# Smaller batches for the last level's norm, two groups in a place, one of them ahead of the tanh

**Profile.** The page is one execution under the profiler, slowest core; times in us unless marked ns, Lnnn a source line. Parts: engine busy times, 40 slices in busy tenths (PEclk is TensorE's granted clock), DMA queues, the critical chain, the costliest instruction groups (busy, mean ns, idle before and its releaser), DMA issues. The chain is left out here.

```text
span 2432.3 us, 28668 instructions
## 1 busy us (share of the span) xinstructions
PE 2204.3 (91%) x8302; PEld 1194.5 (49%) x8302; DVE 2003.0 (82%) x3988; ACT 1665.4 (68%) x2549; POOL 1369.9 (56%) x1237
## 2 busy tenths in 40 slices
PE   5888999989999999999998989979999999988991
PEld 3444555545555555555554545544545545544440
DVE  4666789978899999999998888868787787789992
ACT  4566787877887888888887878755445445456662
POOL 4878888878861444444443332227627637457656
PEclk8999999999999999999999999989999999999995
DMA  4223445535454444444443333233323333353321
GB/s 140 80 88 128 158 146 181 169 129 165 155 162 135 157 144 153 152 156 155 156 155 139 134 139 135 106 121 96 87 81 106 87 88 111 93 163 107 93 73 43
DMA packets 220717, 307.94 MB, mean 127 GB/s; under 512 B 29476, under 2 KB 157210, under 8 KB 220306
## 3 DMA queue, kind: packets, MB, share of 16 engines
q1 hardware_dynamic: 187842, 255.66, 31.0%
q0 software_dynamic: 31360, 50.38, 8.3%
q10 hardware_dynamic: 1360, 0.07, 0.0%
HBM read 126.92 MB, written 180.36 MB: 126 GB/s over the span
## 5 line engine op out<-in xcount | busy, mean ns | idle before, releaser
L813 PE MATMUL pU<-hT,whT 128*128 128x512 f32 x1608 | 763.7, 609 | 70.4 <-ACT zS L1180 60.0
L813 PEld LDWEIGHTS pU<-hT,whT 128*128 128x128 f32 x1608 | 290.0, 193 | 378.0 <-issue 319.7
L1180 ACT ACTIVATE rS<-pU,brz 128x1024 f32<-128x1024 f32 (+2 forms) x309 | 289.1, 936 | 169.1 <-PE pU L1151 93.3
L1180 ACT ACTIVATE zS<-pU,brz 128x1024 f32<-128x1024 f32 (+2 forms) x309 | 286.4, 927 | 42.0 <-PE pU L813 27.4
L1559 DVE SCALAR_TENSOR_TENSOR rS<-pU,b,rS 128x1024 f32<-128x1024 f32 x183 | 233.3, 1275 | 61.9 <-ACT rS L1180 33.0
L626 POOL TENSOR_SCALAR rsP<-agP 128x16 f32<-128x16 f32 (+1 forms) x49 | 44.5, 907 | 412.5 <-DVE agP L1541 365.5
L813 PE MATMUL pU<-x1T,whT 128*128 128x512 f32 x588 | 272.5, 593 | 0.0
L1476 ACT ACTIVATE rS<-rS,b 128x512 f32<-128x512 f32 (+1 forms) x126 | 90.2, 715 | 238.9 <-DVE rS L1961 193.4
L1575 DVE TENSOR_TENSOR dS<-dS,zS 128x1024 f32<-128x1024 f32 x183 | 223.0, 1218 | 22.4 <-ACT zS L1180 7.6
L1568 DVE TENSOR_TENSOR dS<-hT,rS 128x1024 f32<-128x1024 f32 x134 | 163.4, 1219 | 94.6 <-ACT rS L1193 93.9
L1193 ACT ACTIVATE rS<-rS,b 128x1024 f32<-128x1024 f32 x183 | 209.3, 1144 | 40.8 <-DVE rS L1559 39.3
(11 more groups left out here) (238 smaller groups left out, 4452.7 us busy)
## 6 DMA issues: line engine op xcount, KB each, us to landing
tx<-stg SPq DMA_DIRECT2D x147, 512.0 KB, 2.8
xr<-in_x_dram SPq DMA_DIRECT2D x49, 512.0 KB, 3.7
tx<-xn SPq DMA_DIRECT2D x49, 512.0 KB, 3.0
xf<-tx SPq DMA_DIRECT2D x36, 512.0 KB, 4.6
out_dram<-vO SPq DMA_DIRECT2D x36, 512.0 KB, 5.5
tx<-stg SPq DMA_DIRECT2D x72, 256.0 KB, 2.2
xr<-tx SPq DMA_DIRECT2D x26, 256.0 KB, 2.8
xd_d<-hE SPq DMA_DIRECT2D x12, 512.0 KB, 5.6
```

The lines of the kernel that those rows point to most:

```text
L813: ins = nc.tensor.matmul(to[:, b * 512:(b + 1) * 512], whT[:, c * P:(c + 1) * P], h[:, b * 512:(b + 1) * 512], start=True, stop=True)
L1180: return nc.scalar.activation(to, of, ACT.Sigmoid, bias=bias)
```

**Old kernel.**

- median of 3 runs: 2434.63 us
- profiled execution, its time: 2434.22 us
- its span in the trace: 2432.3 us
- PE busy: 2204.3 us (91%)
- DVE busy: 2003.0 us (82%)
- ACT busy: 1665.4 us (68%)
- POOL busy: 1369.9 us (56%)
- DMA queue q1, share of 16 engines: 31.0%
- DMA queue q0 (indirect), share of 16 engines: 8.3%

**Task.**

```python
x = _layernorm(x + _L0_gnn_ref(x, edge_index, ...), axis=-1)

x0 = x
for l in range(4):
    m = x @ weight[l]
    agg = segment_sum(m[src], dst, num_segments=n_nodes)
    gi = agg @ w_ih.T + b_ih
    gh = x @ w_hh.T + b_hh
    r = sigmoid(i_r + h_r)
    z = sigmoid(i_z + h_z)
    n = tanh(i_n + r * h_n)
    x = (1.0 - z) * n + z * x

gnn = x + x0
out = _layernorm(x0 + gnn, axis=-1)
```

**Patch.** The batches of the last level go from 5, 5, 5, 5, 3, 2 groups to 5, 4, 4, 3, 3, 2, 2, 1, 1. A place now takes up to two groups (or units) instead of one. The first of the two is normed between the reset gate and the tanh of the step, the second where the norm was before, after the update gate. So steps with a norm are followed by steps with none. The means and variances get a second buffer, and the aggregation of a batch waits for the last use of the buffer two batches back instead of the square root of the batch before. By the new lists group 16 of the last level (step 117) is normed in the step of group 21 (step 122), and groups 21 and 22, 23 and 24 after the last step; before, group 16 was normed in the step of group 23, group 17 in the last step and groups 18 to 24 after it.

```diff
--- before.py
+++ after.py
@@ -260,7 +260,7 @@
         eps_G, rstd_G, nmr_G = sem("eps_ready_G"), sem("rstd_ready_G"), sem("nmr_ready_G")
 
         BE = []
-        for l, sizes in ((None, [4, 4, 4, 5, 5, 4]), (LEVELS - 1, [5, 5, 5, 5, 3, 2])):
+        for l, sizes in ((None, [4, 4, 4, 5, 5, 4]), (LEVELS - 1, [5, 4, 4, 3, 3, 2, 2, 1, 1])):
             first = 0
             for n in sizes:
                 BE.append([AT[l, k] for k in range(first, first + n)])
@@ -271,9 +271,12 @@
         NORMED = {}
         for batch in BE:
             for q in batch:
-                NORMED[max([batch[-1] + 3] + [p + 1 for p in NORMED])] = q
+                at = max([batch[-1] + 3] + list(NORMED))
+                if len(NORMED.get(at, [])) == 2:
+                    at += 1
+                NORMED[at] = NORMED.get(at, []) + [q]
         stE_ = sb("stE", [P, BLOCKS, 6])
-        agE = sb("agE", [P, BLOCKS, 2])
+        agE = [sb(f"agE{i}", [P, BLOCKS, 2]) for i in range(2)]
         sdE = sb("sdE", [P, BLOCKS])
         rsE = [sb(f"rsE{i}", [P, BLOCKS]) for i in range(2)]
         nmE = [sb(f"nmE{i}", [P, BLOCKS]) for i in range(2)]
@@ -604,8 +607,9 @@
                     sp.wait_ge(ee_ready, n + 1)
                     sp.dma_start(edge_rows(tx[m + 1], N, p * JE, blocks_e(p)),
                                  stE[n % 2][:, 0:blocks_e(p), :]).then_inc(st_edge[n % 2], 16)
-                if ORDER[NORMED.get(q - 1, -1)][0] is None:
-                    store_unit(NORMED[q - 1])
+                for p in NORMED.get(q - 1, []):
+                    if ORDER[p][0] is None:
+                        store_unit(p)
 
             for a in range(3):
                 sp.wait_ge(st_out[a], 16 * ((KEPT + 2 - a) // 3))
@@ -1453,7 +1457,7 @@
                 if k:
                     act.wait_ge(rsE_ready, k)
                 n = batch_blocks(k)
-                nc.scalar.activation(sdE[:, 0:n], agE[:, 0:n, 1], ACT.Sqrt).then_inc(sdE_ready, 1)
+                nc.scalar.activation(sdE[:, 0:n], agE[k % 2][:, 0:n, 1], ACT.Sqrt).then_inc(sdE_ready, 1)
 
             def last_norm(q):
                 k, j0 = in_batch(q)
@@ -1469,6 +1473,8 @@
                 act.wait_ge(r_filled, DENSE + q + 1)
                 act.wait_ge(h_ready, DENSE + max(q - 1, 0))
                 sigmoid(rE[a][:, 0:w], U[0][:, a * 512:a * 512 + w], brz[:, 0:1]).then_inc(r_ready, 1)
+                for p in NORMED.get(q, [])[:1]:
+                    last_norm(p)
                 if l is None:
                     act.wait_ge(t_ready, DENSE + q + 1)
                 else:
@@ -1483,14 +1489,15 @@
                 for k in range(len(BE)):
                     if q == BE[k][-1] + 2:
                         deviations(k)
-                if q in NORMED:
-                    last_norm(NORMED[q])
+                for p in NORMED.get(q, [])[1:]:
+                    last_norm(p)
             for at in sorted(NORMED):
                 if at >= len(ORDER):
-                    for k in range(len(BE)):
-                        if NORMED[at] == BE[k][0] and BE[k][-1] + 2 >= len(ORDER):
-                            deviations(k)
-                    last_norm(NORMED[at])
+                    for p in NORMED[at]:
+                        for k in range(len(BE)):
+                            if p == BE[k][0] and BE[k][-1] + 2 >= len(ORDER):
+                                deviations(k)
+                        last_norm(p)
 
         @block.vector
         def _(dve):
@@ -1923,14 +1930,14 @@
                     return
                 ins.then_inc(statsE_ready, 1)
                 dve.wait_ge(statsE_ready, k + 1)
-                if k:
-                    dve.wait_ge(sdE_ready, k)
-                n = batch_blocks(k)
+                if k >= 2:
+                    dve.wait_ge(nmE_ready, k - 1)
+                n, ag = batch_blocks(k), agE[k % 2]
                 for j in range(n):
-                    ins = V.bn_aggr(agE[:, j, :], stE_[:, j, :])
+                    ins = V.bn_aggr(ag[:, j, :], stE_[:, j, :])
                 ins.then_inc(varE_ready, 1)
                 dve.wait_ge(varE_ready, k + 1)
-                V.tensor_scalar(agE[:, 0:n, 1], agE[:, 0:n, 1], EPS, None, ALU.add).then_inc(epsE_ready, 1)
+                V.tensor_scalar(ag[:, 0:n, 1], ag[:, 0:n, 1], EPS, None, ALU.add).then_inc(epsE_ready, 1)
 
             def last_scale(k):
                 n = batch_blocks(k)
@@ -1941,11 +1948,11 @@
                 rs, of = rsE[k % 2][:, 0:n], sdE[:, 0:n]
                 chain(V.reciprocal(rs, of))
                 chain(V.tensor_tensor(of, rs, rs, ALU.mult))
-                chain(V.tensor_tensor(of, of, agE[:, 0:n, 1], ALU.mult))
+                chain(V.tensor_tensor(of, of, agE[k % 2][:, 0:n, 1], ALU.mult))
                 chain(V.tensor_scalar(of, of, -0.5, 1.5, ALU.mult, ALU.add))
                 V.tensor_tensor(rs, rs, of, ALU.mult).then_inc(rsE_ready, 1)
                 dve.wait_ge(rsE_ready, k + 1)
-                V.scalar_tensor_tensor(out=nmE[k % 2][:, 0:n], in0=agE[:, 0:n, 0], scalar=-1.0, in1=rsE[k % 2][:, 0:n],
+                V.scalar_tensor_tensor(out=nmE[k % 2][:, 0:n], in0=agE[k % 2][:, 0:n, 0], scalar=-1.0, in1=rsE[k % 2][:, 0:n],
                                        op0=ALU.mult, op1=ALU.mult).then_inc(nmE_ready, 1)
 
             scan(0)
```

**Forecast.** GpSimd's indirect stores were taken to bound the end: issue ending near 2403, plus 1.7 for batches and 1 for node units, gives about 2405.5, -17.4 us with an unchanged tail, so 2417 us, range 2411 to 2424.

**Outcome.** New time over old: 0.9919, so faster.

With the change the kernel takes 2415.48 us (median of 4 runs, 2415.15 to 2416.14) against 2434.89 us (4 runs, 2434.26 to 2435.79) for the kernel before on the same chip: ratio 0.9919, 95% interval 0.9904 to 0.9935, so 19.4 us less. The profiled execution has a span of 2414.3 us against 2432.3: 18.0 less.

The account below looks back on a forecast made before the run.

Parts of the forecast that it names:

- What set the end: On GpSimd, 98 indirect stores at 1.287 us each set the end, with 22 us lost waiting for norms.
- Which group binds: Last level: group 16, normed in group 21's step, out at about 2359.2; 34 blocks then take 43.8 us.
- 2.7 for steps grown longer: Steps before group 21: +1.7 us for the batches and +1 us for norms in node-unit steps.
- The price of the batches: Batch steps before group 21: five at 2.6 us instead of three at 3.8, 13.0 against 11.3, +1.7 us.
- The step that missed: the units: Steps of node units: the gap ahead of the tanh is shorter, so the norm there costs +1 us in all.
- The other side: Edge steps: two extra batches at 3.8 us, ten steps delayed 1.64 each, about 24 us, ending about 2439; slower 0.03.

**Why the prediction was right.**

**What set the end.** The prediction said that GpSimd's 98 indirect stores set the end, at 1.287 us each, and that they idled for norms that came late. That is the main cause: the kernel got 19.4 us faster because GpSimd, which still issues all 98 stores, hardly waits for a norm any more. The time between the start of the first store and the end of the last fell from 147.87 to 130.21 us, its extra idle time from 21.7 to 1.4 us, and what follows the last store is 9.42 us in both. Two runs bear it out. With one store per group, 25 instead of 98, the kernel before took 2410.5 us, less than the changed kernel with all stores. And with half of its stores left out it still had 15 in a row to issue behind the last step, and ended at 2415.5 us. The steps themselves are hardly shorter: from the first reset gate of the edge phase, the part of the kernel that takes the edge rows through the four levels, to the last it is 743.3 us before and 741.4 after.

**Which group binds.** It said that group 16, normed between the reset gate and the tanh of group 21's step, would be the last that GpSimd waits for, out at about 2359.2 plus 2.7 for steps grown longer. The trace has the only long wait just there: the norm ends at 2359.20 and the store starts at 2360.01. It then gave 34 x 1.287 = 43.8 us for the stores left; they took 44.9, since three take 1.4 to 1.5 us while the steps run. Last store ended: 2405.5 forecast (the terms as written add up to 2405.7), 2404.88 measured.

That this figure came out within a microsecond is in part luck. The norm of group 16 ended 2.7 us sooner than forecast, as the step started 2.25 us sooner (below) and the wait for the scales was 0.88 us instead of 1.3. Against that, the sum left out the 0.81 us from the end of the norm to the start of its store, and the 34 stores took 1.1 us more than their price.

Group 16 also binds by little. Its wait is 1.4 us beyond the usual pause, and all other stores go out back to back from the first, at 2274.67, which follows the gathers on GpSimd without a wait. Group 21, the first normed after the last step, has its norm done near 2385.7 and its first store out at 2387.18, some 0.7 us after it could have gone. So norms that come earlier still could bring this kernel 1.4 us at most; what is left is the number of the stores, their price and when the first of them starts.

**The price of the batches.** It put a smaller batch at 2.6 us where a batch of five had been 3.8. The 3.8 is the batch step alone; the step behind it was 0.5 us shorter than a plain one, which the sum left out. Counted over its step and the next, against two steps of 6.03, the old batch costs 9.78 + 5.53 - 12.06 = 3.25 us; the new ones cost 2.46 (five groups), 2.27 (four) and 2.11 (three). The extra 1.2 us that five against three batches cost by this up to group 21 is near the 1.7 forecast. With the sizes of before and the new places a batch of five costs 2.5 us as well, so most of the saving per batch is that no norm stands between the two table loads, and little is its size.

**The step that missed: the units.** It charged +1 us for the norm ahead of the tanh in the steps of node units. The edge phase instead reaches the last level 1.1 us sooner: steps 96 and 97, which no longer hold a norm after the update gate, take 4.30 and 4.56 us instead of 4.84 and 4.97, and the batch step 98 behind them 8.89 instead of 9.47. The other unit steps with a norm ahead of the tanh change by 0.14 us or less. The last batch of units (the half tiles of nodes), whose batch step is the second of the last level, saves another 0.8 us (9.69 + 5.53 before, 8.16 + 6.23 after). This is why group 21's step starts 0.7 us sooner from the start of the edge phase, and not 2.7 later; the dense phase, 1.2 us longer in this execution, hides part of it.

**The other side.** The strongest way to a slower kernel that it named was that the norm ahead of the tanh delays its step by its whole 1.64 us. It does not: behind a batch of five, two of the three steps that hold one stay at 6.02 and 6.03 us, and only the first goes from 5.53 to 6.27, as it waits 0.9 us for the scales. With both norms of a place after the update gate the kernel took 2431.6 us, 16.1 us more than with the change and near the 16.4 us that was feared for the norms ahead of the tanh.

**How the parts add up.** Smaller batches alone: 2441.6 us against 2436.9, slower by 0.2%. Two in a place alone: 2424.5 us. Both: 2415.5 us. The sizes cost time by themselves. They bring 10.1 us, counted from the first reset gate of the edge phase, once the places are there: with the new places and the old sizes GpSimd still idled 5.5 and 6.2 us for two batches of five.

On the table loads the Trainium skill, "ScalarE: Activation LUTs", section "What ACT_TABLE_LOAD costs", gives 1283 ns for the load, which the trace shows (1.28 us), and a drain of 1380 ns with it, 2.66 us for each switch. Here the two switches with the square roots between them take 2.82 us in all (2353.16 to 2355.98), so the drain does not show as time in this kernel; the measurement decides.

**What to carry to other kernels.**

When an engine with a fixed price per item ends a kernel, lay its items out from the last one back: at each group, the time when it becomes ready plus the items left times the price, and the largest of these sums is the end. The same sum from the start of the first item, with all items left, is the best that earlier groups can bring. Making groups ready earlier in the middle counts as much as at the end, and batch size and place in the step have to be changed together, since the sizes alone cost 5 us here, the places alone gained 12, and both together 19. Put extra work into the idle slot of an engine's step, not behind the work that the next step waits for: with both norms of a place behind the update gate the kernel's span was 15 us longer than with one of them in the idle slot ahead of the tanh.

**What the runs showed of the hardware.**

An indirect store of 128 rows of 512 bytes occupies GpSimd for 0.98 us and is followed by 0.30 us, the same from one group to the next as within a group. Where GpSimd waits for a norm, the store starts 0.8 us after the norm ends: from 2359.20 to 2360.01 in the changed kernel. In the kernel before with one store per group the norms behind the last step end every 1.54 us, and the stores follow them at that pace, with pauses of 0.56 us (the norm that ends at 2388.18, the store at 2388.97). While VectorE and ScalarE work, some take 1.02 to 1.51 us: 15 such in the changed kernel and 5 in the kernel before; behind the last step there is none. That cost 2.6 us of the gain. What makes them longer was not tried.

From the end of the last such store to the end of the span 9.0 to 9.5 us pass in all kernels, whether 25, 49 or 98 stores were made, so it is no queue of data that drains there. In the changed kernel the last packet of the stores' queue ends at 2405.7, 0.8 us behind the last store. The Trainium skill, "DMA: Bandwidth & Descriptors", section "Anatomy of one DMA — SWDGE (gpsimd) path", gives about 2 us of fixed cost for a DMA from GpSimd, most of it the receipt of the last write. No run here shows that part by itself, and what the rest of the 9.4 us is stays open.
